# Expert layers: the bias term on another engine, the router's logits from another operand

**Profiler page.** How to read it: one execution, slowest core, us unless ns; L and a number is a source line. 1 busy time by engine, 2 the same in 40 slices (tenths; PEclk the granted TensorE clock), 3 DMA queues, 4 the chain that set the end, 5 groups by cost and what they waited for, 6 DMA issues and landing times.

```text
span 833.4 us, 12216 instructions
## 1 busy us (share of the span) xinstructions
PE 712.0 (85%) x4784; PEld 490.8 (59%) x4784; DVE 443.3 (53%) x1355; ACT 287.4 (34%) x534; POOL 66.7 (8%) x87
## 2 busy tenths in 40 slices
PE   5679998997776869689989955696899999999997
PEld 2667676665434545345656643364666867777776
DVE  5557686176685442435876456554553353353431
ACT  1348675440222332322222221333143343333422
POOL 4200010040500000100100000000000000000000
PEclk9659999999687965559999996699899999999999
DMA  4710030500000003000101003000001100200000
GB/s 133 167 45 1 2 144 1 202 1 0 0 1 0 1 0 152 0 1 1 39 0 39 1 1 75 1 2 1 1 1 50 53 1 14 88 1 1 2 13 13
DMA packets 11865, 26.03 MB, mean 31 GB/s; under 512 B 801, under 2 KB 10273, under 8 KB 10785
## 3 DMA queue, kind: packets, MB, share of 16 engines
q1 hardware_dynamic: 11664, 25.13, 9.4%
q10 hardware_dynamic: 144, 0.13, 0.1%
HBM read 18.33 MB, written 0.52 MB: 23 GB/s over the span
## 4 chain that ended last, share of the span: by engine, by line
PE 56%; DVE 11%; ACT 2%; POOL 2%; issue 2%; DVEq 0%; ACTq 0%
PE bank L894 56%; DVE arena L1836 2%; POOL RS L651 1%; DVE XN L1649 1%; POOL W_scratch L697 1%; DVE hidden L1813 1%; DVE X L1449 1%; DVE st L1640 1%; ACT hidden L742 0%; DVE W_scratch L1964 0%; ACT W_scratch L855 0%; ACT W_scratch L742 0%; DVE arena L1466 0%; DVE V L1649 0%; DVE mv L1643 0%
## 5 line engine op out<-in xcount | busy, mean ns | idle before, releaser
L732 ACT ACTIVATE hidden<-bank,small 128x512 f32<-128x512 f32 x154 | 105.5, 687 | 159.1 <-PE bank L894 159.0
L894 PE MATMUL bank<-arena 128*128 128x512 f32 (+1 forms) x288 | 132.2, 592 | 0.0
L894 PEld LDWEIGHTS bank<-arena,hidden 128*128 128x128 f32 x1024 | 118.2, 192 | 12.9 <-issue 10.5
L894 PE MATMUL bank<-arena,hidden 128*128 128x128 f32 x1024 | 118.5, 275 | 1.2 <-DVE W_scratch L1964 1.2
L894 PE MATMUL bank<-XT,W_scratch 128*128 128x512 f32 x200 | 106.6, 670 | 0.0
L1964 DVE SCALAR_TENSOR_TENSOR W_scratch<-bank,comb,W_scratch 128x128 f32<-128x128 f32 x128 | 36.0, 344 | 107.4 <-PE bank L894 107.4
L894 PEld LDWEIGHTS bank<-W_scratch,hidden 128*128 128x128 f32 x560 | 69.4, 196 | 25.5 <-issue 16.9
L651 POOL TENSOR_TENSOR RS<-VE,mhalf 128x4 f32<-128x4 f32 (+1 forms) x24 | 28.3, 1180 | 687.2 <-DVE VE L1645 337.6
L894 PE MATMUL bank<-W_scratch,hidden 128*128 128x128 f32 x560 | 70.8, 281 | 9.9 <-DVE arena L1836 5.7
L894 PEld LDWEIGHTS bank<-arena 128*128 128x128 f32 (+1 forms) x288 | 49.2, 191 | 46.6 <-issue 45.5
L894 PEld LDWEIGHTS bank<-XT,W_scratch 128*128 128x128 f32 x200 | 39.8, 216 | 40.6 <-issue 35.2
(11 more groups left out here) (231 smaller groups left out, 965.2 us busy)
## 6 DMA issues: line engine op xcount, KB each, us to landing
arena<-w_dram SPq DMA_DIRECT2D x4, 2048.0 KB, 7.9
W_scratch<-w_dram SPq DMA_DIRECT2D x1, 3072.0 KB, 11.1
q<-hidden SPq DMA_DIRECT2D x12, 128.0 KB
W_scratch<-w_dram SPq DMA_DIRECT2D x1, 1536.0 KB, 6.3
k<-W_scratch SPq DMA_DIRECT2D x12, 128.0 KB
q<-W_scratch SPq DMA_DIRECT2D x12, 128.0 KB
W_scratch<-w_dram SPq DMA_DIRECT2D x1, 1344.0 KB, 9.2
small<-small_dram SPq DMA_DIRECT2D x1, 1319.5 KB, 14.6
```

The lines of the kernel that those rows point to most:

```text
L732: act.activation(dst, src, func, **kw).then_inc(act_drained, 1)
L894: return pe.matmul(dst, lhsT, rhs, start=start, stop=stop, is_transpose=turn or None, skip_group_check=True)
```

**Starting point.**

| what | value |
|---|---|
| three executions | 831.17, 835.46, 837.2 us; median 835.46 us |
| the profiled execution | 835.0 us; its span 833.4 us, mean granted clock 0.885 |
| busy: PE, DVE, ACT, POOL | 712.0, 443.3, 287.4, 66.7 us |
| chain that ended last, 600 us to the end | PE 97.6% |
| one group of four 128x128 transposes on PE, expert layers | 0.60 us |
| power -1/2 on GpSimd, 128x4 | 1.0 us |
| PE idle just before 598.74 us | 2.51 us, released by VectorE's layer norm |

**Task.**

```python
def _moe_layer(x, rw, rb, g, b, w1, b1, w2, b2):
    logits = jnp.einsum('bsh,he->bse', x, rw) + rb
    probs = jax.nn.softmax(logits, axis=-1)
    vals, idx = jax.lax.top_k(probs, K)
    vals = vals / vals.sum(axis=-1, keepdims=True)
    mu = x.mean(axis=-1, keepdims=True)
    xc = x - mu
    xhat = xc * jax.lax.rsqrt((xc * xc).mean(axis=-1, keepdims=True) + EPS)
    xe = xhat[None] * g[:, None, None, :] + b[:, None, None, :]
    h = jax.nn.gelu(jnp.einsum('ebsh,ehf->ebsf', xe, w1) + b1[:, None, None, :], approximate=False)
    y = jnp.einsum('ebsf,efh->ebsh', h, w2) + b2[:, None, None, :]
    expert_out = x[None] + y
    comb = jnp.einsum('bsk,bske->bse', vals, jax.nn.one_hot(idx, E, dtype=x.dtype))
    return jnp.einsum('bse,ebsh->bsh', comb, expert_out)
```

**Modification.** The transpose of the weights (`ct`) and the bias products on TensorE go; GpSimd makes the bias term with seven passes over 128x512, from a copy of b2 that a DMA puts on all partitions. In layers 1 to 3 the logits come from the transposed normed tokens, `turned`, corrected by each token's standard deviation (`dev`), its mean and the column sums of the router weights (`base`, `gsum`), so that the un-normed tokens are no longer transposed. The `tail` gets three small VectorE operations.

```diff
-        if (e, c) == (0, 3):
-            out += of(name, hf, "ct")
...
-            use("a", "xt"), use("a", "xh"), use("d", "logits")
+            if name == "moe0":
+                use("a", "xt")
+            use("a", "xh"), use("d", "logits")
...
+            for hf in range(2):
+                sp.wait_ge(norm_done[hf], NORM["ffn2"] + 1)
+            sp.dma_start(b2all, b2_in).then_inc(b2_loaded, 16)
...
                 if part == "tail" and name != "moe3" and (name, hf) != ("ffn1", 1):
                     rsqrt(T)
+                if part == "bias":
+                    l = int(name[3])
+                    if (l, hf) == (0, 0):
+                        pool.wait_ge(b2_loaded, 16)
+                    C = combs[hf][:, 0:T * E3].rearrange("p (t e) -> p t e", t=T)
+                    def weighted_bias(dst, e):
+                        return pool.tensor_tensor(dst, C[:, :, e].unsqueeze(2).broadcast_to([P, T, D]),
+                                                  b2all[:, l, e, :].unsqueeze(1).broadcast_to([P, T, D]), ALU.mult)
+                    pool.wait_ge(comb_ready, seen(comb_ready))
+                    weighted_bias(bias3[hf], 0)
+                    settle(weighted_bias(btmp, 1))
+                    for e in range(2, E3):
+                        settle(pool.tensor_tensor(bias3[hf], bias3[hf], btmp, ALU.add))
+                        settle(weighted_bias(btmp, e))
+                    pool.tensor_tensor(bias3[hf], bias3[hf], btmp, ALU.add).then_inc(bias_ready, 1)
...
-                pe.wait_ge(act_drained, turns[name, hf, "a", "xt"].drained)
-                tokens(turns[name, hf, "d", "logits"], XT[:, hf, :], sm("g3w")[:, l * E3:(l + 1) * E3], E3)
+                turn, which = turns[name, hf, "d", "logits"], "xt" if l == 0 else "xh"
+                pe.wait_ge(act_drained, turns[name, hf, "a", which].drained)
+                if (l, hf) == (0, 0):
+                    mm(bank(turn)[:, T * E3:(T + L3) * E3], sm("ones"), sm("g3w"), start=True, stop=True)
+                tokens(turn, (XT if l == 0 else turned)[:, hf, :], sm("g3w")[:, l * E3:(l + 1) * E3], E3)
...
-                        turn_tiles(at["a", "xt"], XN[:, hf, :, :] if l == 0 else Z[l % 2][hf])
+                        if l == 0:
+                            turn_tiles(at["a", "xt"], XN[:, hf, :, :])
                         turn_tiles(at["a", "xh"], XH[:, hf, :, :])
...
-                    if part == "ct":
-                        b_ = bank(at["d", "combT"])
-                        pe.wait_ge(comb_ready, seen(comb_ready))
-                        for t in range(T):
-                            last = mm(b_[0:E3, t * P:(t + 1) * P], combs[hf][:, t * E3:(t + 1) * E3], ident,
-                                      start=True, stop=True)
-                        last.then_inc(dve_filled, 1)
-                    if part == "bias":
-                        pe.wait_ge(dve_drained, at["d", "combT"].drained)
-                        tokens(at["d", "bias"], combT, few("b2", L3 * D)[:, l * D:(l + 1) * D], D)
...
+                    if l == 0:
+                        rb = bc(sm("g3b")[:, l * E3:(l + 1) * E3], [P, T, E3], 1)
+                        drained(dve.tensor_tensor(K, src, rb, ALU.add), turn)
+                    else:
+                        drained(dve.tensor_tensor(K, src, bc(dev[hf][:, :], [P, T, E3], 2), ALU.mult), turn)
+                        settle(dve.tensor_tensor(K, K, base[hf][:, :, :], ALU.add))
...
-                if name[:3] == "moe" and part == "ct":
-                    turn = at["d", "combT"]
-                    drained(dve.tensor_copy(combT, take(turn)[0:E3, :]), turn)
                 if name[:3] == "moe" and part == "bias":
-                    turn = at["d", "bias"]
-                    b_ = take(turn)
+                    dve.wait_ge(bias_ready, seen(bias_ready))
                     for t in range(T):
-                        last = dve.scalar_tensor_tensor(znew[:, t, :], z[:, t, :], csum[hf][:, t:t + 1], b_[:, t * D:(t + 1) * D],
+                        last = dve.scalar_tensor_tensor(znew[:, t, :], z[:, t, :], csum[hf][:, t:t + 1], bias3[hf][:, t, :],
                                                         ALU.mult, ALU.add)
-                    drained(last, turn)
+                    settle(last)
...
                         layernorm(znew, XH[:, hf, :, :]).then_inc(norm_done[hf], 1)
+                        l = int(name[3]) + 1
+                        dve.tensor_tensor(dev[hf][:, :], VE[:, 0:T], RS[:, 0:T], ALU.mult)
+                        settle(dve.tensor_tensor(base[hf][:, :, :], bc(mv[:, :, 0], [P, T, E3], 2),
+                                                 bc(gsum[:, l * E3:(l + 1) * E3], [P, T, E3], 1), ALU.mult))
+                        settle(dve.tensor_tensor(base[hf][:, :, :], base[hf][:, :, :],
+                                                 bc(sm("g3b")[:, l * E3:(l + 1) * E3], [P, T, E3], 1), ALU.add))
```

More of the change, by code:

```diff
@@ L167, in layers @@
     return out
-ROWS = {"sel": (0, NB * MH), "b2": (32, E3), "er": (64, HD)}
+ROWS = {"sel": (0, NB * MH), "er": (64, HD)}
 def _columns(parts):
@@ L334, in plan @@
         if kind == ("moe", "head"):
-            use("a", "xt"), use("a", "xh"), use("d", "logits")
+            if name == "moe0":
+                use("a", "xt")
+            use("a", "xh"), use("d", "logits")
         if name[:3] == "moe":
-            if part == "ct":
-                use("d", "combT")
-            if part == "bias":
-                use("d", "bias")
             if part[0] == "h" and part != "head":
@@ L360, in shared, with build @@
     return [dl for dl in range(H) if dl not in OWN_DISTANCES[hf]]
-def build(nc, x_in, ctx_in, ctxT_in, small_in, w0_in, w1_in, w2_in, w3_in, out):
+def build(nc, x_in, ctx_in, ctxT_in, small_in, w0_in, w1_in, w2_in, w3_in, b2_in, out):
     with ExitStack() as stack:
@@ L414, in build @@
         csum = [sb(f"csum{hf}", [P, T]) for hf in range(2)]
-        combT = rt[32:32 + E3, 0:HALF]
+        dev = [sb(f"dev{hf}", [P, T]) for hf in range(2)]
+        base = [sb(f"base{hf}", [P, T, E3]) for hf in range(2)]
+        gsum = sb("gsum", [P, L3 * E3])
         ps = [stack.enter_context(nc.psum_tensor(f"bank{i}", [P, 512], F32)) for i in range(8)]
@@ L504, in build @@
         mu3, v3, r3 = (spare(3072 + 64 * s, T * H) for s in range(3))
+        b2all = W[:, 3072:3072 + L3 * E3 * D].rearrange("p (l e d) -> p l e d", l=L3, e=E3)
+        bias3, btmp = [CX[:, hf, :, :] for hf in range(2)], W[:, 5120:5632].rearrange("p (t d) -> p t d", t=T)
         Z = [[cut(W, 512 * (2 * s + hf), T, D) for hf in range(2)] for s in range(2)]
@@ L551, in build @@
         comb_ready = sem("comb_ready")
+        b2_loaded = sem("b2_loaded")
+        bias_ready = sem("bias_ready")
         xe_ready = sem("xe_ready")
@@ L758, in _ @@
                 elif part in ("head", "hx"):
-                    drain(at["a", "xt"], XT[:, hf, :])
+                    if ("a", "xt") in at:
+                        drain(at["a", "xt"], XT[:, hf, :])
                     if name[:3] == "moe":
@@ L1939, in _ @@
                     src = take(turn)[:, 0:T * E3].rearrange("p (t e) -> p t e", t=T)
-                    rb = bc(sm("g3b")[:, l * E3:(l + 1) * E3], [P, T, E3], 1)
-                    drained(dve.tensor_tensor(K, src, rb, ALU.add), turn)
+                    if (l, hf) == (0, 0):
+                        dve.tensor_copy(gsum[:, :], BANK[turn.bank][:, T * E3:(T + L3) * E3])
+                    if l == 0:
[4 more added lines that the diff above has]
+                        settle(dve.tensor_tensor(K, K, base[hf][:, :, :], ALU.add))
                     top2_of_softmax(comb, E3)
@@ L2044, in layout @@
     s["rows"][ROWS["er"][0]:ROWS["er"][0] + HD, 0:S] = i["L0_xattn_Er"].T
-    s["rows"][ROWS["b2"][0]:ROWS["b2"][0] + E3, :] = i["L3_ffn_b2"].transpose(1, 0, 2).reshape(E3, L3 * D)
     s["g0w"], s["g1w"], s["g1b"], s["g2w"] = i["L0_ffn_gate_w"].T, i["L1_ffn_gate_w"].T, rows(i["L1_ffn_gate_b"]), i["L2_ffn_wg"].T
@@ L2080, in layout @@
     return {"x": i["x"].reshape(2 * HALF, D), "ctx": i["ctx_1024"].reshape(2 * HALF, D),
-            "ctxT": i["ctx_1024"].reshape(2 * HALF, D).T, "small": small, "w0": w0, "w1": w1, "w2": w2, "w3": w3}
+            "ctxT": i["ctx_1024"].reshape(2 * HALF, D).T, "small": small, "w0": w0, "w1": w1, "w2": w2, "w3": w3,
+            "b2": rows(i["L3_ffn_b2"]).reshape(P, L3, E3, D)}
 def kernel(**inputs):
```

**Effect.** Slower: a run takes 3.0% more time than it did.

The changed kernel takes 860.66 us (median of four executions, 857.42 to 862.2), against 835.46 us before: 1.0304 times as long, 95% interval 1.0255 to 1.0353. The profiled execution has a span of 858.4 us, 25.0 us more than before. The forecast was slower, 850 us, with 828 to 862 us as its range.

A forecast was written before the change was run, and what follows sets the result against it. From 600 us on, TensorE (PE) was taken to bound the kernel. Less work against new waits gave net +3 us, 838 us; the low clock's 12 us made it 850 us, range 828 to 862 us.

The forecast's parts named there:

- The mechanism: In six layer-halves VectorE's additions wait for GpSimd's bias, expert 2's input stands behind them, and TensorE waits about 3.9 us.
- The start of expert 2: In one later half: bias ready near 713.9 us, TensorE starts expert 2 near 715.9 us instead of 712.0 us.
- its own terms: Bias ready near 713.9 us, then VectorE's four additions, 1.12 us, and half of 1.24 us for expert 2's input.
- passes of 0.9 us: GpSimd's bias passes with broadcast operands at about 0.9 us: wait under 2 us, clock holds, kernel about 825 us.
- The sum without the clock: All eight halves: six lose 6.6 us, the first and last save perhaps 4 us; net +3 us, 838 us.
- 2.8 us of work less in a half: On TensorE: weight transpose 1.04 us, bias products 1.15 us and, in the later layers, four transposes 0.60 us removed.
- The clock: After TensorE's waits: half speed over 6 us costs 3 us, and in four of six halves 12 us.

**Why the prediction was right on the sign and short on the size.**

**The mechanism was right.** The main cause of the slowdown: VectorE's step that adds the bias waits for seven GpSimd passes, and the input of expert 2 stands behind it in VectorE's order, so TensorE idles in six of the eight layer-halves, 20.2 us in all, and at each wait its clock falls to half for 7 to 10 us, which costs 22.5 us more than before. Against this stand 18.5 us of work taken off TensorE from the second half on. Putting that one step of VectorE behind the inputs of experts 2 and 3 turned 860.66 us into 818.96 us, 2% under the kernel before, with GpSimd's work as it was.

**The start of expert 2 was forecast well.** The prediction put the bias at 8.8 us behind the power of the tail, from a GpSimd row of 1.27 us per pass, and the wait at 3.9 us (its own terms, 713.9 + 1.12 + 0.62 us, give 715.6 us for the start of expert 2, not 715.9, and so 3.6 us). Measured: 8.4 us, since the products with two broadcast operands took 1.05 us and only the additions 1.27 us; and waits of 3.2 us in five halves and 4.2 us in one. What it named as the way to a faster kernel, passes of 0.9 us, did not come about. The Trainium skill, GPSIMD Engine Reference, section "Elementwise — side-by-side cycle accounting", puts a two-input operation at about 2.6 cycles an element at 1.2 GHz; by that a pass of 512 elements is 1.1 us, an estimate from that page which lies between the two measured forms.

**The sum without the clock was close.** The forecast had 2.8 us of work less in a half; where the bias is made one half earlier and nothing waits for it, a half took 29.45 us against 32.24 us before, 2.8 us less. For all eight halves it had 21 us of work less and 23 us of waits more, with the first half and the last spared the wait: net +3 us. Measured from the second half on: -18.5 us of work, where the forecast's share is 18.9 us, and +20.0 us of idle time; so the waits were some 3 us shorter than forecast. The first half saved its work, as forecast: the changed kernel came to its expert layers 1.6 us later (530.94 against 529.35 us), after blocks whose steps the change leaves as they were, and was 0.1 us ahead at 582.35 us. It then lost 0.85 us, because the low stretch of the clock behind a wait of 6.26 us, which both kernels have, ended near 587.9 us instead of 586.3 us. So TensorE began the second half 0.74 us late. Why the blocks ahead took 1.6 us longer in this one profile the traces do not show.

**The clock was the term that was mis-sized.** The prediction gave 12 us: four of six halves, 3 us each, from one low stretch of over 6 us. All six waits brought a low stretch, three of about 7 us and three of about 10 us, and these cost 24.2 us, 4.0 us each on average. The one low stretch that the kernel before had there shrank, from 3.4 us lost to 1.7, so the difference is 22.5 us. With 22.5 in place of 12 the forecast of 850 us becomes 860.5 us; that this falls on the measured 860.66 us is partly luck: the forecast's waits were 3 us too long, and the first half, which was to save 2 us, ended 0.7 us late. With each wait filled by four useless products of 0.86 us the kernel took 835.32 us, with the bias as late as ever: 25 us of the slowdown hang on the clock that falls when TensorE stands idle. The 16 us from there to the 818.96 us of the reordered kernel are the waits themselves, which the useless products only fill. The Trainium skill, TensorE: Matmul & The Clock Gate, section "Why this matters for your kernels", warns that idle gaps between bursts of products bring the engine back to half its clock; the granted clock here, 1.00 before a 3.2 us wait and 0.50 when the work came back, agrees.

**The rewritten logits and the longer tail are not the cause.** Alone, with the bias left on TensorE, they make the kernel 0.4% faster (833.67 us against 836.17 us).

**What was overlooked, and cost little.** While GpSimd makes its passes, the layer norm's four operations on VectorE took 4.55 us instead of 1.12. In the changed kernel they are done at 685.4 us, before TensorE wants their result. With VectorE's bias step put late the inputs of experts 2 and 3 fall beside the passes, take 2.75 us instead of 1.00, and leave 2.9 us of waits. Making the bias one half earlier instead, out of the way of the layer norm, gave 821.86 us: five halves without any wait, each 0.5 us shorter than with the late step, and the one whose order was not changed still waiting 4.2 us with a low clock behind it.

**What to carry to other kernels.**

Work moved to an idle engine is paid where its result is awaited: look at what stands behind that wait in the waiting engine's order, and put the wait behind whatever the bounding engine needs next. TensorE's idle time was paid twice here, once for the wait (20.2 us) and once for the low clock that came with it (24.2 us), and waits of 3 to 4 us in six halves turned a gain of 2% into a loss of 3%.

**What the runs showed of the hardware.**

Most of VectorE's operations on SBUF alone that ran beside GpSimd's passes took longer; one that reads PSUM did not. By form, first in the kernel before, then in the changed one (busy us, mean ns | idle before), and then two rows of the timeline where the bias was made in the half before:

```profile
...
L1363 DVE TENSOR_SCALAR V<-W_scratch,mv,RS 128x128 f32<-128x128 f32 x24 | 6.7, 342 | 6.7 <-POOL RS L651 6.7
...
```

```profile
...
L1985 DVE SCALAR_TENSOR_TENSOR W_scratch<-bank,comb,W_scratch 128x128 f32<-128x128 f32 x116 | 32.6, 344 | 82.1 <-PE bank L918 82.1
L1382 DVE TENSOR_SCALAR V<-W_scratch,mv,RS 128x128 f32<-128x128 f32 x24 | 27.3, 1195 | 6.8 <-POOL RS L657 6.8
...
L2003 DVE TENSOR_TENSOR base<-base,small 128x16 f32<-128x16 f32 x6 | 6.8, 1130 | 0.2
...
```

```profile
...
688.02 1.27 POOL L725 TENSOR_TENSOR CX<-CX,W_scratch 128x512 f32<-128x512 f32 x1
688.24 1.13 DVE L1985 SCALAR_TENSOR_TENSOR W_scratch<-bank,comb,W_scratch 128x128 f32<-128x128 f32 x4 [2.23 <-PE bank L918]
...
```

The layer norm's operations (L1382, L1363 before) went from 342 to 1,195 ns, and the small addition (L2003) has 175 ns with the bias on TensorE. Two small operations ahead of it (L2000, L2001) kept 150 and 162 ns; they start as one pass ends and the next begins. The weighted addition from PSUM (L1985) lies clear of the passes in the changed kernel, and beside them, where the bias was made in the half before, four of it still take 1.13 us. GpSimd's multiplications took 1.05 us with and without VectorE's operations beside them. The Trainium skill, SBUF — State Buffer, section "Who interferes with whom", tells of a pair of ports that the two engines share as an exclusive lock, taken by VectorE instructions in a two-port mode or with two SBUF inputs; whichever comes second waits for the other's end. The four operations in 4.55 us, about one GpSimd pass each, agree with that; no trace here shows the ports themselves.

The low stretch of the clock was not of one length: waits of the same 3.2 us were followed by 7 us in two halves and by 10 us in three, and the wait of 4.2 us by 7 us. In five of the six halves the clock fell while TensorE still idled, 0.1 to 0.7 us before its work came back, and in one 1.3 us behind that. What decides between 7 and 10 us no run here shows.
